# Three rotating decay buffers instead of four, and a new order of GpSimd's work, in the last stage of a four-layer network

## The chip, the cores and the metric

The kernel is one program on one core of a Trainium2 chip. Its engines are called as in the profile: PE (TensorE, matmuls), PEld (its weight loads), DVE (VectorE), ACT (ScalarE), POOL (GpSimd), SP (SyncE, which here only issues DMAs). The metric is the device time in microseconds (us), the median of three executions.

## The reference

Four layers run one after the other over x, 8 batches of 512 positions with 128 features. Each normalises x, runs one sequence mixer and one feed-forward branch, and adds their gated product: `x = x + s * silu(f)`. The change lies in the mixer of the last layer, a state-space layer with four heads. Cut to what it comes to in the kernel, for one batch and one head:

```
proj = u @ W_in                     # z, x, B, C, dt, A, trap, angles
theta = cumsum(angles * dt)
K = rope(rmsnorm(B) + B_bias, theta); Q = rope(rmsnorm(C) + C_bias, theta)
ell = cumsum(a * dt)
decay[i, j] = exp(ell[i] - ell[j])  for j <= i, else 0
S1 = (Q K^T) * g1 * decay           # g1, g2: weights of a key for its own step and the next
S2 = (Q Kprev^T) * g2 * decay
y = (S1 @ x + S2 @ xprev + D * x) * silu(z)
out = y @ W_out
```

The kernel does not cut the sequence into chunks. It forms a whole causal 512 x 512 matrix of weighted decays for each head, multiplies it by the products of keys and queries, and multiplies the result by x.

## The kernel before, in words

The phases of the network stand one behind the other, with a barrier of all engines between them. The last long one is `ssm_phase` (L2283 on), eight batches `i` of four heads `h`. Each engine has its own program, written by hand in a fixed order; semaphores tie them together. An engine that waits holds up everything behind it in its own program.

The matrix of one head lives in the tile `dec`: four strips of keys (`jk` = 0 to 3) of 512, 384, 256 and 128 columns, 1280 in all (`SPAN`). Before the change `dec` has one buffer for each head. A head goes through these steps:

- PE `spread(h)` (L2385) spreads cosines and sines. DVE `prepare(h)` makes `t2`, `t3` (L2624, L2626) and then `low` (L2636). POOL `turned(h)` (L2526, two instructions) adds `t2` and `t3` into `kq`, the turned keys and queries. PE `products(h)` (L2396) multiplies them into PSUM banks 0 to 2, all of which the next head uses again, so `products(h)` also waits for head h-1's `weigh`.
- ACT writes the decays, `exp`, into `dec` (L2504, L2506), seven instructions a head.
- POOL `steps(h)` (L2536 twice, L2542) builds `mm`, the weights of the diagonal blocks, from constants and columns alone. POOL `weighed(h)` (L2550, four instructions) multiplies the four diagonal blocks of `dec` by it.
- DVE `weigh(h)` (L2647, L2650, seven instructions) multiplies `dec` by the products in PSUM. It waits for `products(h)` and for `weighed(h)`.
- PE `outputs(pair)` (L2408) multiplies x by `dec`, for heads 0 and 1 together, later for 2 and 3.

The orders within one batch are, on DVE: prepare 0, prepare 1, weigh 0, prepare 2, weigh 1, prepare 3, weigh 2, `add_angles` of the next batch (L2578, L2580), weigh 3, `one_turn` of the next batch (L2585 to L2596; its last instruction raises the semaphore `clamp`), and `y` (L2669). On PE: products 0, products 1, products 2, outputs (0, 1), angles of the next batch (L2326), products 3, keys, queries and gates of the next batch (L2326, six passes), means (L2338), outputs (2, 3). ACT takes the gates of the next batch (L2456) after the decays of head 3. POOL begins a batch when `clamp` is raised.

Of the kernel before, what the change touches and what calls it, by code (L numbers as in the profile page):

```python
# [13 lines left out]
ACT = mybir.ActivationFunctionType  # L14
AX = mybir.AxisListType

B, T, C = 8, 512, 128
# [946 lines left out]
SPAN = 2 * T + 256  # L964
# [1320 lines left out]
def ssm_phase(nc, K):  # L2285
# [3 lines left out]
    H = 4  # L2289
    TWO_PI_HI, TWO_PI_LO = 6.28125, float(2 * np.pi - 6.28125)  # L2290
    MAGIC = 1.5 * 2.0 ** 23
    Q_, K_ = 0, 1
    with ExitStack() as ctx:
        S = sems(nc, ctx, "ss", "dx bcps ang pj2 xt sq ms std rs norm at th n n1 c1 c2 clamp "
                 "sin abs cos cosm turn yz sps s z0 z0sb z1 z1sb")
# [5 lines left out]
        sq, xt, th = sb("sq", 2, T), sb("xt", NB, 256), sb("th", 3, T)  # L2301
        dtb, ellb, low = sb("dtb", 2, T), sb("ellb", H, T), sb("low", 2, NB, 128)
        tb, t2, t3 = sb("tb", 2, T), sb("t2", 2, 2, T), sb("t3", 2, 2, T)
        kq, dec = sb("kq", 2, 2, T), sb("dec", H, SPAN)
        mm, own = sb("mm", H, NB, 128), sb("own", NB, 128)
        y = sb("y", 2, T)
        block = ctx.enter_context(nc.Block())
# [16 lines left out]
        def _(pe):  # L2324
# [41 lines left out]
            def turn(i):  # L2366
                pe.wait_ge(S["yz"], i)
                pe.wait_ge(S["z1sb"], i + 1)
                for j in range(NB):
                    last = pe.matmul(ps[:, 5 + j // 2, (j % 2) * 256:(j % 2) * 256 + 256],  # L2370
                                     XN[:, i * T + j * 128:i * T + (j + 1) * 128],
                                     W("in")[:, 256:512], start=True, stop=True)
                last.then_inc(S["pj2"], 1)
                if i:
                    out(i - 1)
                pe.wait_ge(S["norm"], i + 1)
                pe.wait_ge(S["cosm"], i + 1)
                pe.wait_ge(S["sin"], i + 1)

                def spread(h):  # L2380

                    if h:
                        pe.wait_ge(HD["t2"][h - 1], i + 1)
                    for n in range(2):
                        last = pe.matmul(ps[:, 3 + n, :], cst(("spread", "spread_sin")[n])[:, h * 128:(h + 1) * 128],  # L2385
                                         th[:, 1 + n, :],
                                         start=True, stop=True)
                    last.then_inc(HD["cps"][h], 1)

                def products(h):  # L2390
                    pe.wait_ge(HD["turned"][h], i + 1)
                    if h:
                        pe.wait_ge(HD["a"][h - 1], i + 1)
                    for jk in range(NB):
                        at, n = KEYS_AT[jk], T - 128 * jk
                        last = pe.matmul(ps[:, at // T, at % T:at % T + n], kq[:, h % 2, K_, jk * 128:(jk + 1) * 128],  # L2396
                                         kq[:, h % 2, Q_, jk * 128:T], start=True, stop=True)
                    last.then_inc(HD["qk"][h], 1)

                def outputs(pair):  # L2400

                    for h in pair:
                        pe.wait_ge(HD["a"][h], i + 1)
                    for jk in range(NB):
                        at, n = KEYS_AT[jk], T - 128 * jk
                        for h in pair:
                            r = slice(64 * (h % 2), 64 * (h % 2) + 64)
                            last = pe.matmul(ps[r, 5 + h // 2, jk * 128:T], xt[:, jk, h * 64:(h + 1) * 64],  # L2408
                                             dec[:, h, at:at + n], start=False,
                                             stop=(jk == NB - 1), skip_group_check=True)  # L2410
                            if jk == NB - 1:
                                last.then_inc(HD["y"][h], 1)

                spread(0)

                pe.wait_ge(S["xt"], i + 1)
                for n in range(2):
                    pe.matmul(ps[:, 5 + n, :], dx[:, n * 128:(n + 1) * 128], XN[:, i * T:(i + 1) * T],
                              start=True, stop=False, skip_group_check=True)
                spread(1)  # L2420
                products(0)
                spread(2)
                products(1)
                spread(3)
                products(2)
                outputs((0, 1))
                if i + 1 < B:
                    angles(i + 1)
                products(3)
                if i + 1 < B:  # L2430
                    keys_and_queries(i + 1)
                    gates(i + 1)
                    means(i + 1)
                outputs((2, 3))
                if i + 1 < B:
                    turned(i + 1)
# [12 lines left out]
        def _(act):  # L2449
# [25 lines left out]
            def turn(i):  # L2475
                def biased(h):

                    if h:
                        act.wait_ge(HD["t2"][h - 1], i + 1)
                    for n in range(2):  # L2480
                        last = act.activation(tb[:, n, :], bc[:, n, :], ACT.Identity,
                                              bias=W("bc_b")[:, n * H + h:n * H + h + 1])
                    last.then_inc(HD["b0"][h], 1)

                act.wait_ge(S["norm"], i + 1)
                biased(0)
                act.wait_ge(S["pj2"], i + 1)
                act.wait_ge(HD["y"][H - 1], i)
                act.activation(xt[:].rearrange("p j f -> p (j f)"), ps[:, 5:7, :].rearrange("p n t -> p (n t)"),
                               ACT.Copy).then_inc(S["xt"], 1)  # L2490
                if i:
                    finish(i - 1)
                for h in range(H):
                    if h + 1 < H:
                        biased(h + 1)

                    act.wait_ge(HD["ell"][h], 16 * (i + 1))
                    act.wait_ge(HD["low"][h], i + 1)
                    act.wait_ge(HD["y"][h], i)
                    for jk in range(NB):  # L2500
                        at, n = KEYS_AT[jk], T - 128 * jk
                        g, o = at // T, at % T
                        fall = COL[:, 3, jk, i * H + h:i * H + h + 1]
                        last = act.activation(dec[:, h, at:at + 128], low[:, h % 2, jk, :], ACT.Exp, bias=fall)  # L2504
                        if n > 128:
                            act.activation(dec[:, h, at + 128:at + n], ellb[:, h, (jk + 1) * 128:T], ACT.Exp,  # L2506
                                           bias=fall)
                    last.then_inc(HD["dec"][h], 1)
                if i + 1 < B:
                    gates_and_roots(i + 1)  # L2510
# [7 lines left out]
        def _(g):  # L2518
# [25 lines left out]
            def weighed(i, h):  # L2544
                g.wait_ge(HD["m2"][h], i + 1)
                g.wait_ge(HD["dec"][h], i + 1)
                for jk in range(NB):
                    at = KEYS_AT[jk]
                    d = dec[:, h, at:at + 128]
                    last = g.tensor_tensor(d, d, mm[:, h, jk, :], ALU.mult)  # L2550
                last.then_inc(HD["dm"][h], 1)

            for i in range(B):

                g.wait_ge(S["clamp"], i + 1)
                steps(i, 0)
                steps(i, 1)
                steps(i, 2)
                steps(i, 3)
                turned(i, 0)  # L2560
                turned(i, 1)
                weighed(i, 0)
                weighed(i, 1)
                turned(i, 2)
                weighed(i, 2)
                turned(i, 3)
                weighed(i, 3)

        @block.vector
        def _(v):  # L2570
# [30 lines left out]
            for i in range(B):  # L2601
# [38 lines left out]
                def weigh(h):  # L2640

                    v.wait_ge(HD["qk"][h], i + 1)
                    v.wait_ge(HD["dm"][h], i + 1)
                    for jk in range(NB):
                        at, n = KEYS_AT[jk], T - 128 * jk
                        g, o = at // T, at % T
                        last = v.tensor_tensor(dec[:, h, at:at + 128], ps[:, g, o:o + 128], dec[:, h, at:at + 128],  # L2647
                                               ALU.mult)
                        if n > 128:
                            last = v.scalar_tensor_tensor(  # L2650
                                out=dec[:, h, at + 128:at + n], in0=ps[:, g, o + 128:o + n],
                                scalar=COL[:, 1, jk, i * H + h:i * H + h + 1], in1=dec[:, h, at + 128:at + n],
                                op0=ALU.mult, op1=ALU.mult)
                    last.then_inc(HD["a"][h], 1)

# [373 lines left out]
```

## Time and profile before

| | us |
|---|---|
| median of 3 runs | 3899.29 (3899.13 to 3904.18) |
| the profiled execution's own time | 3899.29 |
| its span in the trace | 3897.6 |
| PE busy | 2617.6 (67%) |
| DVE busy | 2361.3 (61%) |
| ACT busy | 1796.8 (46%) |
| POOL busy | 1067.4 (27%) |

The profiled execution is the median run itself; 1.7 us of it lie outside the span. Busy time is an average over many unlike phases. `ssm_phase` covers about 3505 to 3880 us of the span, a tenth of it, and only there does the kernel change. In the page's view of the span in 40 slices these are the last four:

```profile
PE   4645354424668756964699997877666877658886
DVE  4787599983645543303555555556836999626666
POOL 0113465530044405840000004420000111106775
```

No engine is busy throughout there. What has to be read is who waits for whom.

### The profile page before, as it was taken

To read this page: it belongs to the slowest core of one execution; us is meant where nothing else is said; L and a number is where in the kernel's file an instruction comes from. 1 tells how busy PE (TensorE), PEld (TensorE's weight loads), DVE (VectorE), ACT (ScalarE), POOL (GpSimd) and SP (SyncE) were. 2 spreads that over 40 slices of the span, in tenths; PEclk is the share of its full clock that TensorE was granted. 3 is DMA by queue.
4 is the path that set the end of the run, shared out by engine and by line. 5 is a ranking of instruction groups with operands and counts; after the bars stand their busy time and mean duration, and the time that the engine had idled before them with its cause. 6 is when DMAs were issued, how large, how long until landed. Compare 5 with 4: busy or idle time off the path is not lost. (4 is left out here: it accounts for less than half of the span.)

```text
span 3897.6 us, 44766 instructions
## 1 busy us (share of the span) xinstructions
PE 2617.6 (67%) x10570; PEld 1146.5 (29%) x10570; DVE 2361.3 (61%) x6077; ACT 1796.8 (46%) x3073; POOL 1067.4 (27%) x1279
## 2 busy tenths in 40 slices
PE   4645354424668756964699997877666877658886
PEld 1211243321222234641233332322222111113332
DVE  4787599983645543303555555556836999626666
ACT  3453233313756521215321126754455999646665
POOL 0113465530044405840000004420000111106775
PEclk8766555555878866876799999988877999879998
DMA  2111764322395413231311103410002111001000
GB/s 104 43 43 43 156 108 81 55 41 74 113 131 106 79 51 72 37 46 41 89 29 29 30 20 67 80 30 0 0 12 78 38 37 36 19 16 42 28 28 33
DMA packets 341773, 210.89 MB, mean 54 GB/s; under 512 B 162009, under 2 KB 327689, under 8 KB 340874
## 3 DMA queue, kind: packets, MB, share of 16 engines
q1 hardware_dynamic: 296850, 181.75, 19.4%
q0 software_dynamic: 27904, 25.46, 4.2%
q10 hardware_dynamic: 16896, 2.36, 0.4%
q8 instruction: 38, 0.62, 0.1%
q14 instruction: 85, 0.70, 0.1%
HBM read 136.44 MB, written 62.52 MB: 51 GB/s over the span
## 5 line engine op out<-in xcount | busy, mean ns | idle before, releaser
L2095 ACT ACTIVATE ca_pw<-ca_ps,ca_mx 128x512 f32<-128x512 f32 x512 | 345.6, 686 | 52.4 <-DVE ca_mx L2121 48.6
L2121 DVE TENSOR_REDUCE ca_mx<-ca_ps 128x1 f32<-128x512 f32 x512 | 320.3, 681 | 15.1 <-PE ca_ps L2051 13.1
L1927 DVE CUSTOM_DVE_ANT_0 mx_sums<-mx_ps,w_cst 128x512 f32<-128x512 f32 (+3 forms) x512 | 220.3, 486 | 153.3 <-PE mx_ps L1905 153.3
L2051 PE MATMUL ca_ps<-ca_qs,ca_ks 128*128 128x512 bf16 x512 | 188.3, 404 | 97.1 <-ACT ca_pw L2095 73.9
L1884 PE MATMUL gm_ps<-gm_h,w_w2f 128*128 128x512 f32 x512 | 245.4, 612 | 0.0
L1705 ACT ACTIVATE ta_pw<-ta_ps,w_cst 128x1280 f32<-128x1280 f32 x128 | 166.3, 1326 | 122.9 <-PE ta_ps L1631 117.2
L1746 POOL MEMSET at_qs<- 128x2048 bf16 x4 | 7.0, 1805 | 638.2 <-POOLq L36 638.2
L1705 ACT ACTIVATE at_pw<-at_ps 128x1280 f32<-128x1280 f32 x128 | 153.9, 1236 | 57.3 <-PE at_ps L1631 57.1
L1959 ACT ACTIVATE gm_h<-gm_ps,w_w2f 128x512 f32<-128x512 f32 x64 | 44.0, 688 | 253.1 <-PE gm_ps L1884 253.1
L2040 POOL DMA_DIRECT2D GX<-ca_osb x128 | 65.0, 508 | 345.0 <-DVE ca_osb L2113 341.8
L1794 DVE TENSOR_TENSOR ta_pw<-ta_pw,w_cst 128x384 f32<-128x384 f32 x128 | 76.6, 608 | 136.6 <-ACT ta_pw L1705 135.7
L550 PE MATMUL ex_hps<-ex_xgt,ex_w 128*128 128x128 f32 x384 | 88.4, 402 | 78.1 <-ACT ex_xgt L663 78.1
L2065 PE MATMUL ca_o<-ca_pw,ca_vs 128*32 128x512 f32 x1024 | 140.0, 619 | 0.0
L2051 PEld LDWEIGHTS ca_ps<-ca_qs,ca_ks 128*128 128x128 bf16 x512 | 43.2, 97 | 310.3 <-ACT ca_pw L2095 254.6
L1794 DVE TENSOR_TENSOR at_pw<-at_pw,w_cb_f 128x384 f32<-128x384 f32 x128 | 72.7, 577 | 92.5 <-ACT at_pw L1705 92.5
L1230 ACT ACTIVATE f_h<-f_hps,w_w 128x512 f32<-128x512 f32 x64 | 44.0, 687 | 180.2 <-PE f_hps L1194 180.2
L1653 PE MATMUL ta_o<-ta_pw,ta_va 128*32 128x512 f32 (+3 forms) x1024 | 104.5, 507 | 31.9 <-POOL ta_pw L1736 31.7
L2396 PE MATMUL ss_ps<-ss_kq 128*128 128x512 f32 (+3 forms) x256 | 91.1, 506 | 47.2 <-DVE ss_dec L2647 37.6
L1254 POOL DMA_INDIRECT Acc<-f_y,f_idx x64 | 109.0, 1704 | 34.4 <-issue 18.3
L1884 PEld LDWEIGHTS gm_ps<-gm_h,w_w2f 128*128 128x128 f32 x512 | 89.3, 189 | 91.7 <-issue 91.7
L1241 POOL DMA_INDIRECT f_xg<-Xt,f_idx x64 | 76.0, 1187 | 133.4 <-DVE f_idx L1280 114.5
L542 PE MATMUL ex_tps<-w_cst,ex_xg 128*128 128x128 f32 x48 | 19.8, 412 | 135.7 <-DMA ex_xg<-Xt,ex_idx 135.7
(554 smaller groups left out, 6944.7 us busy)
## 6 DMA issues: line engine op xcount, KB each, us to landing
Pd<-s_p SPq DMA_DIRECT2D x64, 384.0 KB, 4.0
ex_w<-e_w SPq DMA_DIRECT2D x48, 256.0 KB
ta_qs<-Pd SPq DMA_DIRECT2D x192, 64.0 KB
ta_ks<-Pd SPq DMA_DIRECT2D x192, 64.0 KB
Qd<-rp_q SPq DMA_DIRECT2D x4, 2048.0 KB, 9.6
ss_ellb<-Rd SPq DMA_DIRECT2D x32, 256.0 KB, 3.3
mx_qs<-Pd SPq DMA_DIRECT2D x192, 32.0 KB
mx_ks<-Pd SPq DMA_DIRECT2D x192, 32.0 KB
```

Source lines behind the costliest of these rows:

```text
L550: last = pe.matmul(hps[:, e % EG, s, :], w1[:, e, s, :], xgt[:, e, :], start=True, stop=True)
L1254: g.indirect_dma_start(Acc, bass.IndirectOffsetOnAxis(ap=idx[:, e, c:c + 1], axis=0), y[:, e % 2, c, :], None, compute_op=ALU.add).then_in ...
L1653: last = pe.matmul(O[32 * a:32 * a + 32, g % 2, jk * 128:T], va[:, jk, h].rearrange("p d x -> p (d x)"), pw[:, h % BUF, at:at + n], start= ...
L1705: act.activation(pw[:, h % BUF, 0:SPAN], ps[:, h % 2, 0:SPAN], ACT.Exp if softmax else ACT.Square, scale=SC[0], bias=0.0 if softmax else c ...
L1794: v.tensor_tensor(three, three, keep.unsqueeze(1).to_broadcast([128, 3, 128]), keeping).then_inc(HD["kept3"][h], 1)
L1884: last = pe.matmul(mps[:, f, :], W(("h1", "h2")[n - 2])[:, j * 512 + f * 128:j * 512 + (f + 1) * 128], src[:, j, :], start=(j == 0), stop= ...
L1927: last = v.tensor_tensor_reduce(out=sums[:, u, at:at + n], in0=ps[:, u, at:at + n], in1=cst("down")[:, T - n:T], scale=-1.0, scalar=3.0e38 ...
L2051: pe.matmul(ps[:, jk, :], ks[:, h // GH % 2, h % GH, jk * 128:(jk + 1) * 128], qs[:, h // GH % 2, h % GH, :], start=True, stop=True).then_ ...
L2065: pe.matmul(O[32 * (h % GH):32 * (h % GH) + M, g % 2, :], vs[:, h % BUF, jk, :], pw[:, h % BUF, jk, :], start=False, stop=last, skip_group ...
L2095: act.activation(pw[:, h % BUF, jk, :], ps[:, jk, :], ACT.Exp, bias=mx[:, h, jk:jk + 1], accum_out=z[:, h, jk:jk + 1]).then_inc(U["exp"][j ...
L2121: v.tensor_reduce(mx[:, h, jk:jk + 1], ps[:, jk, :], AX.X, ALU.max, negate=True).then_inc(U["top"][jk], 1)
L2396: last = pe.matmul(ps[:, at // T, at % T:at % T + n], kq[:, h % 2, K_, jk * 128:(jk + 1) * 128], kq[:, h % 2, Q_, jk * 128:T], start=True, ...
```

## The change

`dec` has three buffers (`DB = 3`) of 3 x 512 columns. Head h of batch i uses buffer (4 i + h) mod 3. So ACT, before it writes the decays of a head, waits for the `outputs` of the head that had the buffer before. For heads 0 to 2 that is a head of the batch before; for head 3 it is head 0 of the same batch, so the decays of head 3 wait for `outputs((0, 1))` of that batch.

In POOL's program `steps(i, 3)` moves from the start of the batch to behind `turned(i, 3)`, `weighed(i, 1)` goes behind `turned(i, 2)`, and `weighed(i, 2)` goes behind `turned(i, 3)` and `steps(i, 3)`. All instructions stay what they were, in kind and number.

```
+    DB = 3
...
-        kq, dec = sb("kq", 2, 2, T), sb("dec", H, SPAN)
+        kq, dec = sb("kq", 2, 2, T), sb("dec", DB, 3, T)
...
-                                             dec[:, h, at:at + n], start=False,
+                                             dec[:, (i * H + h) % DB, at // T, at % T:at % T + n], start=False,
...
-                    act.wait_ge(HD["y"][h], i)
+                    act.wait_ge(HD["y"][(h + 1) % H], i + 1 if h >= DB else i)
...
                 steps(i, 0)
                 steps(i, 1)
                 steps(i, 2)
-                steps(i, 3)
                 turned(i, 0)
                 turned(i, 1)
                 weighed(i, 0)
+                turned(i, 2)
                 weighed(i, 1)
-                turned(i, 2)
+                turned(i, 3)
+                steps(i, 3)
                 weighed(i, 2)
-                turned(i, 3)
                 weighed(i, 3)
```

The other changed lines only address `dec` in the new way, on ACT, POOL and DVE.

POOL's program in the second batch, before. `ss_mm<-w_cst`, `ss_own<-w_cst` and `ss_mm<-ss_mm` are `steps`, `ss_kq` is `turned` (two instructions a head), `ss_dec` is `weighed` (four a head). The first three rows are `steps(3)`:

```order
L2536 TENSOR_TENSOR ss_mm<-w_cst,COL 128x512
L2536 TENSOR_TENSOR ss_own<-w_cst,COL 128x512
L2542 TENSOR_TENSOR ss_mm<-ss_mm,ss_own 128x512
L2526 TENSOR_TENSOR ss_kq<-ss_t 128x512 x4
L2550 TENSOR_TENSOR ss_dec<-ss_dec,ss_mm 128x128 x8
L2526 TENSOR_TENSOR ss_kq<-ss_t 128x512 x2
L2550 TENSOR_TENSOR ss_dec<-ss_dec,ss_mm 128x128 x4
L2526 TENSOR_TENSOR ss_kq<-ss_t 128x512 x2
L2550 TENSOR_TENSOR ss_dec<-ss_dec,ss_mm 128x128 x4
```

The same place of POOL's program now, from `turned` of heads 0 and 1 on (all lines are one further down):

```order
L2527 TENSOR_TENSOR ss_kq<-ss_t 128x512 x4
L2551 TENSOR_TENSOR ss_dec<-ss_dec,ss_mm 128x128 x4
L2527 TENSOR_TENSOR ss_kq<-ss_t 128x512 x2
L2551 TENSOR_TENSOR ss_dec<-ss_dec,ss_mm 128x128 x4
L2527 TENSOR_TENSOR ss_kq<-ss_t 128x512 x2
L2537 TENSOR_TENSOR ss_mm<-w_cst,COL 128x512
L2537 TENSOR_TENSOR ss_own<-w_cst,COL 128x512
L2543 TENSOR_TENSOR ss_mm<-ss_mm,ss_own 128x512
L2551 TENSOR_TENSOR ss_dec<-ss_dec,ss_mm 128x128 x8
```

Before, eight `weighed` instructions in a row are heads 0 and 1; now the eight in a row are heads 2 and 3, and two `turned` and one `steps` stand ahead of them.

## Rows read from the trace of the kernel before

**Rows 1.** Waits of six batches (3559.8 to 3830.5): us in total, times, longest us.

```profile
POOL ss_mm L2536 <- DVE ss_th L2596: 29.7, 6, 5.0
DVE ss_dec L2647 <- POOL ss_dec L2550: 28.1, 12, 4.1
```

**Rows 2.** Timeline of POOL, seventh batch: start us, us, instruction, count, idle before.

```profile
3795.73 1.04 POOL L2536 TENSOR_TENSOR ss_mm<-w_cst,COL 128x512 f32<-128x512 f32 x1
...
3799.47 2.88 POOL L2526 TENSOR_TENSOR ss_kq<-ss_t 128x512 f32<-128x512 f32 x2 [0.35 <-DVE ss_t L2626]
...
3813.44 2.89 POOL L2526 TENSOR_TENSOR ss_kq<-ss_t 128x512 f32<-128x512 f32 x2 [3.09 <-DVE ss_t L2626]
3817.23 1.70 POOL L2550 TENSOR_TENSOR ss_dec<-ss_dec,ss_mm 128x128 f32<-128x128 f32 x4 [0.90 <-ACT ss_dec L2504]
3819.77 2.89 POOL L2526 TENSOR_TENSOR ss_kq<-ss_t 128x512 f32<-128x512 f32 x2 [0.83 <-DVE ss_t L2626]
3822.99 2.62 POOL L2550 TENSOR_TENSOR ss_dec<-ss_dec,ss_mm 128x128 f32<-128x128 f32 x4 [0.33 <-ACT ss_dec L2504]
```

**Rows 3.** Timeline of DVE, seventh batch.

```profile
3815.12 0.29 DVE L2647 TENSOR_TENSOR ss_dec<-ss_ps,ss_dec 128x128 f32<-128x128 f32 x1 [1.16 <-PE ss_ps L2396]
...
3817.10 0.68 DVE L2624 SCALAR_TENSOR_TENSOR ss_t<-ss_ps,ss_tb 128x512 f32<-128x512 f32 x1
...
3820.21 0.28 DVE L2647 TENSOR_TENSOR ss_dec<-ss_ps,ss_dec 128x128 f32<-128x128 f32 x1
...
3823.12 0.69 DVE L2578 TENSOR_TENSOR ss_th<-ss_ps,ss_dtb 128x512 f32<-128x512 f32 x1 [0.86 <-PE ss_ps L2326]
...
3825.71 0.29 DVE L2647 TENSOR_TENSOR ss_dec<-ss_ps,ss_dec 128x128 f32<-128x128 f32 x1 [0.35 <-POOL ss_dec L2550]
```

**Rows 4.** Timeline of PE, seventh batch.

```profile
3811.00 4.09 PE L2396 MATMUL ss_ps<-ss_kq 128*128 128x512 f32 x8 [4.45 <-DVE ss_dec L2647]
3814.92 1.88 PE L2385 MATMUL ss_ps<-ss_th,w_cst 128*128 128x512 f32 x4
3817.32 2.39 PE L2396 MATMUL ss_ps<-ss_kq 128*128 128x512 f32 x8 [0.52 <-DVE ss_dec L2647]
3819.65 2.38 PE L2408 MATMUL ss_ps<-ss_dec,ss_xt 128*64 128x512 f32 x16
...
3822.92 2.32 PE L2396 MATMUL ss_ps<-ss_kq 128*128 128x512 f32 x8
3825.07 2.74 PE L2326 MATMUL ss_ps<-XN,w_w3a 128*128 128x512 f32 x6
```

**Rows 5.** Timeline of ACT, seventh batch.

```profile
3820.37 0.40 ACT L2504 ACTIVATE ss_dec<-ss_low,COL 128x128 f32<-128x128 f32 x1 [3.28 <-issue]
...
3822.87 1.28 ACT L2456 ACT_TABLE_LOAD   x1
3827.85 0.60 ACT L2456 ACTIVATE ss_zs<-ss_ps 128x512 f32<-128x512 f32 x1 [3.70 <-PE ss_ps L2326]
```

**Rows 6.** Windows of the seventh batch: busy by engine, PEclk (granted clock), DMA share, GB/s.

```profile
3811.00:3814.00 3.00, 3.00 (x4) 1.45 (x5) 2.96 (x5) 0.61 (x1) 0.56 (x1) 0.50 0.00 1
...
3822.00:3827.00 5.00, 5.00 (x17) 2.75 (x16) 3.75 (x8) 2.13 (x4) 3.28 (x5) 1.00 0.22 52
```

**Rows 7.** Timeline of POOL, fourth batch, head 2.

```profile
3677.64 2.88 POOL L2526 TENSOR_TENSOR ss_kq<-ss_t 128x512 f32<-128x512 f32 x2 [3.09 <-DVE ss_t L2626]
```

**Rows 8.** Timeline of PE, fourth batch, then the end of the eighth.

```profile
3675.20 4.61 PE L2396 MATMUL ss_ps<-ss_kq 128*128 128x512 f32 x8 [4.45 <-DVE ss_dec L2647]
3679.60 2.74 PE L2385 MATMUL ss_ps<-ss_th,w_cst 128*128 128x512 f32 x4
...
3688.01 2.42 PE L2396 MATMUL ss_ps<-ss_kq 128*128 128x512 f32 x8 [0.15 <-POOL ss_kq L2526]
...
3872.08 4.07 PE L2408 MATMUL ss_ps<-ss_dec,ss_xt 128*64 128x512 f32 x16 [2.24 <-DVE ss_dec L2647]
```

**Rows 9.** Timeline of DVE, the cosine step in two batches.

```profile
3703.63 0.41 DVE L2612 TENSOR_SCALAR ss_th<-ss_th 128x512 f32<-128x512 f32 x1
...
3838.43 1.19 DVE L2612 TENSOR_SCALAR ss_th<-ss_th 128x512 f32<-128x512 f32 x1
```

More of the change, by code:

```diff
@@ L2503, in turn @@
                         fall = COL[:, 3, jk, i * H + h:i * H + h + 1]
-                        last = act.activation(dec[:, h, at:at + 128], low[:, h % 2, jk, :], ACT.Exp, bias=fall)
+                        last = act.activation(dec[:, (i * H + h) % DB, g, o:o + 128], low[:, h % 2, jk, :], ACT.Exp, bias=fall)
                         if n > 128:
-                            act.activation(dec[:, h, at + 128:at + n], ellb[:, h, (jk + 1) * 128:T], ACT.Exp,
+                            act.activation(dec[:, (i * H + h) % DB, g, o + 128:o + n], ellb[:, h, (jk + 1) * 128:T], ACT.Exp,
                                            bias=fall)
@@ L2548, in weighed @@
                     at = KEYS_AT[jk]
-                    d = dec[:, h, at:at + 128]
+                    d = dec[:, (i * H + h) % DB, at // T, at % T:at % T + 128]
                     last = g.tensor_tensor(d, d, mm[:, h, jk, :], ALU.mult)
@@ L2646, in weigh @@
                         g, o = at // T, at % T
-                        last = v.tensor_tensor(dec[:, h, at:at + 128], ps[:, g, o:o + 128], dec[:, h, at:at + 128],
+                        last = v.tensor_tensor(dec[:, (i * H + h) % DB, g, o:o + 128], ps[:, g, o:o + 128], dec[:, (i * H + h) % DB, g, o:o + 128],
                                                ALU.mult)
@@ L2650, in weigh @@
                             last = v.scalar_tensor_tensor(
-                                out=dec[:, h, at + 128:at + n], in0=ps[:, g, o + 128:o + n],
-                                scalar=COL[:, 1, jk, i * H + h:i * H + h + 1], in1=dec[:, h, at + 128:at + n],
+                                out=dec[:, (i * H + h) % DB, g, o + 128:o + n], in0=ps[:, g, o + 128:o + n],
+                                scalar=COL[:, 1, jk, i * H + h:i * H + h + 1], in1=dec[:, (i * H + h) % DB, g, o + 128:o + n],
                                 op0=ALU.mult, op1=ALU.mult)
```

## The prediction

> **What bounds the kernel now.** I read the table of waits for the last stage first, then the timelines of POOL, DVE, PE and ACT over one batch side by side, then the windows for the clock. The change touches one stage of eight batches, some 45 us each, so only that stage is read.
>
> The waits say two things. DVE waits for POOL's `weighed` twice a batch: 28.1 us in six batches, 12 times [rows 1]. And POOL itself stands idle 5.0 us at the start of each batch until DVE raises `clamp` [rows 1]. POOL is thus no full engine, but some of its answers are waited for. The heads of a batch form one chain. `products(h)` needs head h-1's `weigh`, since they share PSUM banks; `weigh(h)` needs `products(h)` and `weighed(h)`; and `products(3)` is followed on PE by the next batch's keys, queries and gates, for which ACT waits (3.70 us idle at 3827.85) [rows 5]. Whatever delays `products(3)` delays the next batch by as much.
>
> What matters is where `weighed` stands today relative to its reader. For head 1 it is done long before; `weigh(1)` starts at 3815.12 and its bracket names PE, not POOL [rows 3]. For head 2 POOL does it from 3817.23 to 3818.93 [rows 2], and `weigh(2)` starts at 3820.21 without any idle time [rows 3]. Both are hidden today: 1.3 us of slack for head 2.
>
> **The change, part by part.** I walk the seventh batch with the new POOL order. Up to `turned(2)` nothing on the path changes: it starts at 3813.44 because DVE's `t2` comes then, 3.09 us after POOL fell idle [rows 2].
>
> Head 1. `weighed(1)` now stands behind `turned(2)`: 3813.44 + 2.89 = 3816.33, plus 1.70 for four instructions (the row of head 2) = 3818.03 [rows 2]. DVE starts 0.10 us after POOL ends (3822.99 + 2.62 = 3825.61, then 3825.71 [rows 2, 3]), so `weigh(1)` starts at 3818.13 instead of 3815.12, 3.0 late. It takes 1.98 (3815.12 to 3817.10 [rows 3]): 3820.11.
>
> Head 3's preparation. From the start of `prepare(3)` at 3817.10 [rows 3] to the start of `turned(3)` at 3819.77 [rows 2] it is 2.67 us. Now: 3820.11 + 2.67 = 3822.78, plus 2.89 for `turned(3)` = 3825.67.
>
> Head 2. Here the large term comes. POOL does `steps(3)` next. Today these three instructions run from 3795.73 to 3799.12 (the start of the next row less its idle time), 3.39 us [rows 2]. So 3829.06; then `weighed(2)`, 1.70: 3830.76; `weigh(2)` at 3830.86 instead of 3820.21, 10.6 late. It takes 1.98: 3832.84. `products(3)` follows a `weigh` by 0.22 (3817.10 to 3817.32 [rows 3, 4]): it starts at 3833.06 instead of 3822.92 [rows 4]. **This is a shift of 10.1 us in this batch.** In words: DVE can do `weigh(2)` only after `turned(3)` and `steps(3)`, and `turned(3)` itself needs what DVE makes before. The two engines now take turns where they worked side by side.
>
> The new chain from the start of `turned(2)` to that of `products(3)` is 19.6 us of fixed pieces; today it is 9.48 in this batch. In the fourth it is 3688.01 - 3677.64 = 10.37 [rows 7, 8], and the shift there 9.2. The eight batches lie close to these two on either side; I take 10.0 x 8 = 80 us, with 9.2 x 8 = 74 as the low end and 10.6 x 8 = 85 (the full delay of `weigh(2)`) as the high one.
>
> The clock. In today's batch PE goes from 3814.92 to 3827.8 nearly without a break, and `products(3)` runs at granted clock 1.00, 2.4 GHz, in 2.32 us [rows 4, 6]. Now PE runs `products(2)` from 3820.11 + 0.22 = 3820.33 for 2.3, `outputs` for 2.3 and the angles for about 1.0 (3821.95, where the 16 passes end, to 3822.92 [rows 4]), so it is out of work at about 3826 and stands still until 3833.06, 7 us. What a pause costs, the rows show: after an idle 4.45 us `products(1)` takes 4.09 instead of 2.39, at 0.50, 1.2 GHz [rows 4, 6], and in the fourth batch 4.61, with the four passes behind it 2.74 instead of 1.88 [rows 4, 8]. So `products(3)` pays 1.7 to 2.3 and its followers 0 to 0.9. Low end nothing, if the pause cost no clock; high end 2.3 for `products(3)`, 0.9 for its followers and 1.7 for `outputs` of heads 2 and 3, which once runs 4.07 instead of 2.38 [rows 4, 8]: 4.9. I take 2.3 x 8 = 18 us, by the row nearest in kind, the same instructions after a pause.
>
> `weigh(3)` then waits for `products(3)`, about 3833.06 + 4.5 = 3837.6. `add_angles` (3823.12 to some 3825.4 today [rows 3]) runs in the gap behind `weigh(2)` and is done before. `clamp` and the gates move with `products(3)`, so their slack against each other is kept.
>
> The third buffer. The decays of head 3 wait for `outputs((0, 1))`, now ending at 3820.33 + 2.3 + 2.3 = 3824.9 (up to 3829.7 if both run at half clock). ACT needs 2.5 for the decays (3820.37 to 3822.87 [rows 5]) and 1.28 for the table: free at 3828.7 to 3833.5. The gates it serves next come no sooner than 3837.6 + 2.7. `weighed(3)` would be done by 3834, `weigh(3)` starts at 3837.6. I cost the buffer at nothing, hidden behind POOL's delay. Without that cover it would still be small: `weigh(3)` would move by about 1.3, and `outputs((2, 3))`, which waits for the means, would hide it. Nothing lies behind SP's queue either: `ell` of head 3 is loaded a batch ahead.
>
> What the move of `steps(3)` gives back. Without it POOL reaches `turned(0)` 3.39 us sooner, but `turned(0)` already waited 0.35 for DVE's `t2` [rows 2]. Zero.
>
> One more row bears on POOL and DVE. The cosine step on DVE takes 0.41 in one batch and 1.19 in another [rows 9], each beside POOL's `steps`; PE's `spread(0)` waits for it, so 0.8 us a batch hangs on when the two meet. The Trainium skill, "SBUF — State Buffer", section "SBUF: two separate sides", says that GpSimd and some VectorE instructions share a port pair as an exclusive lock, and that the loser blocks for the whole of the other's instruction; the two durations agree. By that rule the shift of phase and the leaving of `steps(3)` could give back 0.8 x 7 = 5.5 us, a sum of 92 instead of 98. I leave it at zero in the sum.
>
> **The sum** is made against the profiled execution's own 3899.29, which is the median too: 3899.3 + 80 + 18 = 3997 us, 2.5% slower.
>
> **The rivals.**
> - The clock isn't paid: PE returns at full clock, or the slow passes are hidden. For it: the eighth batch's pauses vary in price. Against: the pause after `weigh(0)` cost clock in both batches shown, 4.09 and 4.61 [rows 4, 8], and the new one is longer. Time: 3899.3 + 80 = 3979.
> - The clock stays down until `outputs((2, 3))`: 4.9 a batch instead of 2.3. For it: the longer pause, and a second new one of 3.5 us ahead of `products(2)` (3816.80 to 3820.33). Against: in the fourth batch full speed was back behind the next four passes. Time: 3899.3 + 80 + 39 = 4018.
> - Faster: POOL's start of batch is the bound. If `turned(0)` in truth waited for POOL's `steps`, and `weighed(1)` and `weighed(2)` had slack enough in their new places, 3.39 x 8 = 27 us would go: 3872. The point from which it decides is `turned(0)`'s wait for DVE, 0.35 us, turning to none, and more than 10 us of slack ahead of `weigh(2)`, where the rows show 1.3. Nearly excluded.
> - Nothing: the stalls vanish in idle time of DVE and PE. For it: DVE is idle for POOL or PE in each batch. Against: the idle pieces beside the moved work (0.86 and 0.35 [rows 3]) are far below 10. Time: 3899.
>
> **How the numbers follow.** Forecast 3997: 0.65, with a range of its own of 3985 to 4008. No clock loss, 3979: 0.17. Clock down for longer, 4018: 0.13. Nothing: 0.02. Faster, 3872: 0.01. The rest, 0.02, is slower by a cause not seen here. The range is 3975 to 4016. Changes below 0.2% can't be told from none here. Faster 0.01, same 0.02, slower 0.97.
>
> **What the profile after would show.** `weigh(2)` (DVE, the first `ss_dec` row behind `prepare(3)`) waits some 7.5 us for POOL `ss_dec` in every batch, `weigh(1)` some 3 us with POOL as releaser; PE `products(3)` has an idle time of about 7 us ahead named after DVE, and takes 4 to 4.6 us; a batch lasts 57 us instead of 45; ACT's decays of head 3 start behind PE's `outputs` without anyone waiting for them. POOL's `turned(0)` waits some 3.7 us for DVE instead of 0.35. I am wrong if `weigh(2)` waits for PE or not at all, if the batch grows by less than 9 us, or if the decays of head 3 turn up as the releaser of POOL or DVE.

## The result and the profile after

The changed kernel takes 3997.05 us (median of 4 runs, 3987.19 to 3998.65) against 3899.21 us (3897.61 to 3904.18). The ratio is 1.0244, with a 95% interval of 1.0225 to 1.0263: slower, by 98 us. The forecast was 3997.

The profiled execution took 3990.1 us, with a span of 3988.4. Its last stage began 8.3 us earlier than in the trace of before, mostly since the feed-forward phase of layer 1, with its indirect DMAs, was shorter in this execution, though its code is the same. So I compare the stage itself, from its first DVE instruction to its last `y`. In all traces that is one number: the start of `ss_dx` and the last start of `ss_y`. Before and after, from the views of these two tiles:

```profile
L2571 DVE TENSOR_TENSOR ss_dx<-w_w3a x1: 426/426/426, 3505.5 to 3505.5; 128x256 f32<-128x256 f32 x1
L2669 DVE TENSOR_TENSOR ss_y<-ss_ps,ss_zs x8: 1224/1225/1226, 3563.1 to 3876.2; 128x1024 f32<-128x1024 f32 x8
```

```profile
L2572 DVE TENSOR_TENSOR ss_dx<-w_w3a x1: 424/424/424, 3497.2 to 3497.2; 128x256 f32<-128x256 f32 x1
L2670 DVE TENSOR_TENSOR ss_y<-ss_ps,ss_zs x8: 1224/1225/1226, 3566.1 to 3965.5; 128x1024 f32<-128x1024 f32 x8
```

The stage grew from 3876.2 - 3505.5 = 370.7 to 3965.5 - 3497.2 = 468.3 us, by 97.6. All of the loss is there.

The waits of the changed kernel in six batches (3610 to 3960; us in total, times, longest us), to set against [rows 1]:

```profile
DVE ss_dec L2648 <- POOL ss_dec L2551: 94.1, 18, 7.5
PE ss_ps L2397 <- DVE ss_dec L2648: 90.5, 19, 6.9
POOL ss_mm L2537 <- DVE ss_th L2597: 60.1, 6, 10.1
```

DVE waited for `weighed` 28.1 us in 12 waits; now it is 94.1 in 18, three a batch. POOL in turn waits 10.1 us for `clamp` at the start of a batch, instead of 5.0. It is the slow part although it has more idle time than before: what is late is its answer, not its capacity.

One batch of POOL's timeline after (start us, us, instruction), to set against [rows 2]:

```profile
3760.03 2.88 POOL L2527 TENSOR_TENSOR ss_kq<-ss_t 128x512 f32<-128x512 f32 x2 [4.75 <-DVE ss_t L2627]
3762.87 1.69 POOL L2551 TENSOR_TENSOR ss_dec<-ss_dec,ss_mm 128x128 f32<-128x128 f32 x4
3769.31 2.88 POOL L2527 TENSOR_TENSOR ss_kq<-ss_t 128x512 f32<-128x512 f32 x2 [4.75 <-DVE ss_t L2627]
...
3774.28 1.26 POOL L2543 TENSOR_TENSOR ss_mm<-ss_mm,ss_own 128x512 f32<-128x512 f32 x1
3775.50 3.35 POOL L2551 TENSOR_TENSOR ss_dec<-ss_dec,ss_mm 128x128 f32<-128x128 f32 x8
```

DVE in the same batch, the starts of `weigh(1)`, `weigh(2)` and `weigh(3)`, to set against [rows 3]:

```profile
3764.66 0.29 DVE L2648 TENSOR_TENSOR ss_dec<-ss_ps,ss_dec 128x128 f32<-128x128 f32 x1 [4.11 <-POOL ss_dec L2551]
3777.29 0.29 DVE L2648 TENSOR_TENSOR ss_dec<-ss_ps,ss_dec 128x128 f32<-128x128 f32 x1 [7.47 <-POOL ss_dec L2551]
3784.14 0.29 DVE L2648 TENSOR_TENSOR ss_dec<-ss_ps,ss_dec 128x128 f32<-128x128 f32 x1 [2.93 <-PE ss_ps L2397]
```

And PE, to set against [rows 4]:

```profile
3766.86 2.39 PE L2397 MATMUL ss_ps<-ss_kq 128*128 128x512 f32 x8 [3.48 <-DVE ss_dec L2648]
...
3779.50 4.61 PE L2397 MATMUL ss_ps<-ss_kq 128*128 128x512 f32 x8 [6.88 <-DVE ss_dec L2648]
3783.90 3.56 PE L2327 MATMUL ss_ps<-XN,w_w3a 128*128 128x512 f32 x6
```

Read the three together. On POOL `turned(2)` at 3760.03 and `weighed(1)` at 3762.87; on DVE `weigh(1)` at 3764.66 and `prepare(3)` behind it; on POOL `turned(3)` at 3769.31, `steps(3)` and `weighed(2)` at 3775.50; on DVE `weigh(2)` at 3777.29; on PE `products(3)` at 3779.50. Each starts when the one before has ended (`turned(3)` when `prepare(3)` has made its `t2` and `t3`), and the work passes from POOL to DVE and back. DVE stands idle 7.47 us while POOL runs `turned(3)`, `steps(3)` and `weighed(2)`, and PE stands idle 6.88 us for DVE. Then `products(3)` takes 4.61 us instead of 2.32, at a granted clock (the column behind POOL's) of 0.50, the lower of the two levels, 1.2 GHz:

```profile
3779.50:3785.00 5.50, 5.50 (x10) 3.17 (x11) 2.53 (x5) 0.00 (x0) 0.00 (x0) 0.50 0.00 1
```

In four of the eight batches `products(2)` is slow too (3.33 to 4.08 us), so that the pause ahead of `products(3)` is shorter there. These are the two in the fourth batch:

```profile
3710.04 4.08 PE L2397 MATMUL ss_ps<-ss_kq 128*128 128x512 f32 x8 [3.75 <-DVE ss_dec L2648]
...
3722.67 4.61 PE L2397 MATMUL ss_ps<-ss_kq 128*128 128x512 f32 x8 [5.19 <-DVE ss_dec L2648]
```

### The profile page after: what moved, and what is told of

The parts are those of the page before. It is cut to its first block and busy times, and to the rows that moved or that the text cites. A ratio compares the mean times of both kernels' runs of the same rounds, so it can differ in the third digit from the quotient of the medians.

```text
span 3988.4 us, 44766 instructions
## 1 busy us (share of the span) xinstructions
PE 2627.3 (66%) x10570; PEld 1145.0 (29%) x10570; DVE 2358.8 (59%) x6077; ACT 1796.8 (45%) x3073; POOL 1059.1 (27%) x1279
## 3 DMA queue, kind: packets, MB, share of 16 engines
q10 hardware_dynamic: 16896, 2.36, 0.4%
## 5 line engine op out<-in xcount | busy, mean ns | idle before, releaser
L2121 DVE TENSOR_REDUCE ca_mx<-ca_ps 128x1 f32<-128x512 f32 x512 | 320.6, 683 | 14.7 <-PE ca_ps L2051 12.6
L2397 PE MATMUL ss_ps<-ss_kq 128*128 128x512 f32 (+3 forms) x256 | 111.7, 598 | 120.4 <-DVE ss_dec L2648 112.6
L2527 POOL TENSOR_TENSOR ss_kq<-ss_t 128x512 f32<-128x512 f32 x64 | 92.1, 1460 | 124.9 <-DVE ss_t L2627 124.9
L2648 DVE TENSOR_TENSOR ss_dec<-ss_ps,ss_dec 128x128 f32<-128x128 f32 x128 | 36.3, 284 | 149.6 <-POOL ss_dec L2551 125.5
L2397 PEld LDWEIGHTS ss_ps<-ss_kq 128*128 128x128 f32 x256 | 62.9, 258 | 187.6 <-issue 166.3
```

The lines of the kernel that those rows point to most:

```text
L2121: v.tensor_reduce(mx[:, h, jk:jk + 1], ps[:, jk, :], AX.X, ALU.max, negate=True).then_inc(U["top"][jk], 1)
L2527: last = g.tensor_tensor(kq[:, h % 2, K_ if n == 0 else Q_, :], t2[:, h % 2, n, :], t3[:, h % 2, n, :], ALU.add)
```

## Experiments

### The order alone

The kernel before with its four buffers, and only the new order in POOL's program:

```
                 steps(i, 2)
-                steps(i, 3)
                 turned(i, 0)
                 turned(i, 1)
                 weighed(i, 0)
+                turned(i, 2)
                 weighed(i, 1)
-                turned(i, 2)
+                turned(i, 3)
+                steps(i, 3)
                 weighed(i, 2)
-                turned(i, 3)
                 weighed(i, 3)
```

> The kernel before with its four decay buffers and ACT's old wait, and only POOL's new order. Theory A (the order carries the whole cost, the third buffer none): 3997 us, as the changed kernel, within 0.3%. Theory B (the decays of head 3, held back until the outputs of heads 0 and 1, carry part of it): clearly under the changed kernel, by B's price of 1.3 us a batch about 3987 us, or less. In the trace A expects ACT's decays of head 3 to start early, and DVE's weigh(2) to wait 7.5 us for POOL all the same.

Measured: 4001.76 us, ratio to the kernel before 1.0278 (1.0261 to 1.0294). The stage takes 468.2 us (`ss_dx` at 3496.1, last `ss_y` at 3964.3), as in the changed kernel, 468.3. ACT's decays of head 3 do start early here, after 6.23 us of idle time that no `outputs` ended. The order carries all of the cost.

### The buffers alone

Three buffers, POOL's order as before:

```
-        kq, dec = sb("kq", 2, 2, T), sb("dec", H, SPAN)
+        kq, dec = sb("kq", 2, 2, T), sb("dec", DB, 3, T)
...
-                    act.wait_ge(HD["y"][h], i)
+                    act.wait_ge(HD["y"][(h + 1) % H], i + 1 if h >= DB else i)
```

> Three rotating decay buffers, POOL's order as before. Theory A: the decays of head 3 start some 2 us later (behind the outputs of heads 0 and 1), weigh(3) and clamp move by about 1.3 us, and the wait for the means hides it: 3899 us, within 0.2%. Theory B: the 1.3 us a batch come through, 3910 us.

Measured: 3894.01 us, ratio 0.9991 (0.998 to 1.0003); the stage takes 370.8 us (before 370.7). The wait is real and visible. This is a row of ACT's timeline in this kernel:

```profile
3736.34 0.40 ACT L2505 ACTIVATE ss_dec<-ss_low,COL 128x128 f32<-128x128 f32 x1 [5.57 <-PE ss_ps L2409]
```

Its releaser is now PE's `outputs`, and `weigh(3)` follows it, 1.59 us after DVE fell idle, where it waited 0.35 in [rows 3]. It costs nothing in seven batches: nobody needs `weigh(3)` that early. In the last batch no work of a next one stands between, `outputs((2, 3))` waits for `weigh(3)` alone, and from `products(3)` to the last `y` it is 10.2 us instead of 8.8: there, once, shows about the 1.3 us that the rival had in every batch.

### steps(3) back at the front

The changed kernel, with only `steps(i, 3)` put back:

```
                 steps(i, 2)
+                steps(i, 3)
                 turned(i, 0)
...
                 turned(i, 3)
-                steps(i, 3)
                 weighed(i, 2)
```

> The changed kernel with steps(3) back at the start of POOL's batch; weighed(1) and weighed(2) stay behind turned(2) and turned(3). Theory A (DVE and POOL take turns along turned(2), weighed(1), weigh(1), prepare(3), turned(3), steps(3), weighed(2), weigh(2)): one link of 3.39 us leaves the chain, so products(3) comes 6.6 us late a batch instead of 10.0, and the pause of PE is about 3.6 us instead of 7, still with 1.7 us of clock: 3899 + 8 x 8.3 = 3965 us. Theory C (steps(3) is the only harmful move): 3899 us.

Measured: 3951.1 us, ratio 1.0148 (1.0129 to 1.0167); the stage takes 422.5 us, 51.8 more than before. The mechanism holds: one link leaves the chain and nearly half of the loss goes with it, so `steps(3)` was neither harmless nor alone to blame. The time was forecast 14 us too high, though. Part of PE's timeline, fourth batch:

```profile
3701.58 4.08 PE L2397 MATMUL ss_ps<-ss_kq 128*128 128x512 f32 x8 [3.70 <-DVE ss_dec L2648]
...
3710.86 2.39 PE L2397 MATMUL ss_ps<-ss_kq 128*128 128x512 f32 x8 [1.84 <-DVE ss_dec L2648]
```

I had expected PE to idle 3.6 us ahead of `products(3)` and to pay 1.7 us of clock. But here the pause ahead of `products(2)` costs the clock (4.08 instead of 2.39), off the path, and what is slow there shortens the next pause to 1.84 us, after which `products(3)` runs at full speed. It is so in six batches; in the first and the last `products(3)` is slow, 4.09 and 3.86 us. From the start of `turned(2)` to that of `products(3)` it is 16.1 us in every batch, in all eight 51.8 more than before: 6.5 us a batch, the chain alone (6.6 expected). Without the 1.7 the forecast would have been 3952.

### weighed(1) behind turned(2)

The kernel before, one move:

```
                 weighed(i, 0)
-                weighed(i, 1)
                 turned(i, 2)
+                weighed(i, 1)
                 weighed(i, 2)
```

> The kernel before with one move in POOL's order: weighed(1) behind turned(2). Theory A: weigh(1) starts about 2.9 us late, and turned(3) and products(3) with it: 23 us in eight batches, and a pause of 3.5 us of PE ahead of products(2) that costs the clock in some batches, 0 to 1.7 us each, 6 in all: 3928 us. Theory C (weigh(1) has slack enough): 3899 us.

Measured: 3922.86 us, ratio 1.007 (1.0047 to 1.0094); the stage takes 391.5 us, 20.8 more, or 2.6 a batch. DVE's start of `weigh(1)` now has a bracket of 4.11 us with POOL `ss_dec`, where [rows 3] has 1.16 with PE. The direction and the size come out: from `turned(2)` to `products(3)` the eight batches take 22.1 us more, where I had 23, and 1.7 us come back at the end of the last batch, where `outputs((2, 3))` takes 2.38 instead of 4.07. The 6 us of clock that I had added are not there: PE stands idle 2.70 to 3.49 us ahead of `products(2)`, which takes 2.39 or 2.40 in all eight batches. This rests on the stage; the interval of the time, 18 to 37 us, leaves room for either.

### steps(3) just ahead of weighed(3)

The kernel before, one move:

```
                 steps(i, 2)
-                steps(i, 3)
                 turned(i, 0)
...
                 turned(i, 3)
+                steps(i, 3)
                 weighed(i, 3)
```

> The kernel before with one move in POOL's order: steps(3) between turned(3) and weighed(3), so that only weighed(3) stands behind it. Theory A: weighed(3), weigh(3) and clamp come 3.2 us later; the outputs of heads 2 and 3 wait for the means until after that, and ACT's sine step has 5 us of slack: 3899 us, within 0.2%. Theory C (steps(3) costs its 3.39 us wherever it stands late): 3926 us.

Measured: 3915.2 us, ratio 1.0049 (1.0032 to 1.0065); the stage takes 390.7 us, 20.0 more. My theory missed this one: I had called it hidden. A row of DVE, the start of `weigh(3)`, and two of PE say why:

```profile
3752.58 0.29 DVE L2647 TENSOR_TENSOR ss_dec<-ss_ps,ss_dec 128x128 f32<-128x128 f32 x1 [2.93 <-POOL ss_dec L2550]
...
3752.39 1.12 PE L2326 MATMUL ss_ps<-XN,w_w3a 128*128 128x512 f32 x2 [0.69 <-ACT ss_zs L2456]
3754.70 3.33 PE L2338 MATMUL ss_ps<-ss_sq,w_cst 128*128 128x512 f32 x4 [1.18 <-DVE ss_dec L2647]
```

L2338 is `means` of the next batch. It writes the PSUM banks that `weigh(3)` reads, and so it waits for `weigh(3)`. I had looked for who waits for `outputs((2, 3))` and had overlooked this reader. In the trace before, `weigh(3)` of the seventh batch starts at 3825.71 [rows 3] and, with the 1.98 us of a `weigh`, ends at 3827.7; `means` starts at 3829.51: 1.8 us of slack, not 5. Here `weigh(3)` starts 5.77 us behind `products(3)` (3746.81), where it was 2.79: 3.0 late. The 1.2 that the slack does not cover are PE's idle 1.18 us in the last row. `means` itself is slower by 1.4 (3.33 instead of 1.95, at a granted clock of 0.59 in that stretch) and the `outputs` behind it by 0.3 (2.67 instead of 2.37). That makes 2.9, and from `products(3)` to the next `turned(2)` it is 38.5 us in six batches instead of 35.5. In the first batch the same two pauses of PE, 0.69 and 1.17 us, stand ahead of `means`, which takes 1.98 at full speed, and the loss is 0.9. More than half of the price of this late wait is the clock.

### Spare matmuls in the pause of the changed kernel

```
                     angles(i + 1)
+                pe.wait_ge(HD["t2"][3], i + 1)
+                for _ in range(6):
+                    project(i, 3, W("in")[:, 512:640])
                 products(3)
```

The three new lines stand behind the condition of `angles(i + 1)` and not inside it, so they run in all eight batches, not in seven as the expectation has it.

> The changed kernel with six spare matmuls of 128x512 on PE, into a PSUM bank that is written anew afterwards, in the pause ahead of products(3) of seven batches. They take about 5.5 of the 5 to 7 us of idle time. If the clock is what makes products(3) take 4.6 us there, it takes 2.4 now at granted clock 1.00, the six passes behind it 2.74, and 7 x 2.3 = 16 us go: 3981 us. If the slow passes have another cause, or are hidden, the time stays at 3997 or rises by the overshoot of the spare work.

Measured: 3976.65 us, ratio to the kernel before 1.0209 (1.0193 to 1.0225). Each taken against the kernel before that was measured with it, that is 81 us more instead of the changed kernel's 98; the stage takes 448.6 us instead of 468.3. PE's timeline:

```profile
3705.02 6.28 PE L2327 MATMUL ss_ps<-XN,w_w3a 128*128 128x512 f32 x14
3713.03 2.40 PE L2397 MATMUL ss_ps<-ss_kq 128*128 128x512 f32 x8 [1.73 <-DVE ss_dec L2651]
3715.26 2.74 PE L2327 MATMUL ss_ps<-XN,w_w3a 128*128 128x512 f32 x6
```

The angles and the spare work fill 6.28 us, and `products(3)` and its followers run at 2.40 and 2.74 us. Added work made the kernel faster, by 17 us in the medians and 19.7 in the stage. From `products(3)` to the next `turned(2)` seven batches take 246.0 us instead of 264.3, 2.6 less a batch; in the last batch `products(3)` is still slow (4.09) and 1.2 us go. Some 2 of the 18 us are no clock of these passes: PE's `spread(0)` waited 0.73 to 0.89 us for the cosine step in the last three batches of the changed kernel and waits 0.15 or 0.16 here. That leaves 2.3 us a batch for the clock, as in the sum. The chain itself did not change: `products(3)` still comes 12.6 us behind `products(2)`.

### Spare matmuls in the pause of the kernel before

```
                 spread(2)
+                pe.wait_ge(S["s"], i)
+                for _ in range(4):
+                    project(i, 7, W("in")[:, 512:640])
                 products(1)
```

> The kernel before with four spare matmuls of 128x512 on PE, into a bank that is free then, in the 4.45 us pause ahead of products(1) of each batch. If the clock alone makes products(1) take 4.0 to 4.6 us instead of 2.4, it takes 2.4 now, and up to 1.9 us a batch go, less what PE's later waits take back (products(2) had waited 0.5 us for DVE after it): 3884 to 3887 us. Rival: DVE and POOL set the pace anyway, 3899 us.

Measured: 3885.74 us, ratio 0.9972 (0.9957 to 0.9986); the stage takes 360.6 us (`ss_dx` at 3507.2, last `ss_y` at 3867.8), 10.1 less. A row of `products(1)`:

```profile
3760.55 2.40 PE L2396 MATMUL ss_ps<-ss_kq 128*128 128x512 f32 x8 [1.02 <-DVE ss_dec L2650]
```

So the old pause, too, cost the clock because PE stood still in it; 1.3 us a batch come out of it, less than the 1.4 to 2.2 that `products(1)` itself gains, since what follows then waits for POOL (0.98 us ahead of `products(2)`).

### weighed(0) ahead of turned(1)

The same reading of the chain, used for a gain. In the kernel before, `weighed(0)` stands behind `turned(1)`, which waits for DVE, while DVE waits for `weighed(0)`:

```
                 turned(i, 0)
-                turned(i, 1)
                 weighed(i, 0)
+                turned(i, 1)
                 weighed(i, 1)
```

`turned(i, 2)`, `weighed(i, 2)`, `turned(i, 3)`, `weighed(i, 3)` follow as before.

> The kernel before with weighed(0) ahead of turned(1) in POOL's order. DVE waits 4.12 us for weighed(0) in each batch, which stands behind turned(1) and turned(1) behind DVE's t2. Theory A (the same reading of the chain, used for a gain): weighed(0) comes 2.7 us sooner, turned(1) 1.9 later, products(1) starts 2 us sooner after a pause of PE of 2.4 instead of 4.45 us, so that the clock may stay up (1.7): 2 to 3.7 us a batch, 3870 to 3883 us. Rival: turned(1), 1.9 us later, holds products(1) back and nothing is gained: 3899 us.

Measured: 3866.62 us, ratio 0.9925 (0.9912 to 0.9939): faster than both kernels, by 29 us and 130 us; the stage takes 343.0 us. The gain is 3.6 us a batch, where 2 to 3.7 were expected. The fifth batch on DVE and on PE, and `products(1)` of the third:

```profile
3705.33 0.29 DVE L2647 TENSOR_TENSOR ss_dec<-ss_ps,ss_dec 128x128 f32<-128x128 f32 x1 [1.83 <-POOL ss_dec L2550]
...
3707.73 2.42 PE L2396 MATMUL ss_ps<-ss_kq 128*128 128x512 f32 x8 [2.36 <-POOL ss_kq L2526]
...
3624.34 3.77 PE L2396 MATMUL ss_ps<-ss_kq 128*128 128x512 f32 x8 [2.36 <-POOL ss_kq L2526]
```

`weigh(0)` waits 1.83 us instead of 4.12. PE's pause ahead of `products(1)` is 2.36 us instead of 4.45, and in this batch `products(1)` takes 2.42: the granted clock is 1.00 over the whole of it. Seven batches have this pause, of 2.35 or 2.36 us: in four the clock is kept, in three it still falls (3.46 to 4.07 us). In the fourth batch the pause is 1.63 and the clock is kept. The rival, that `turned(1)` takes the place of the wait, is right in that the releaser's name is now POOL's `ss_kq`, and wrong in the size.

### The same with three buffers

```
-        kq, dec = sb("kq", 2, 2, T), sb("dec", H, SPAN)
+        kq, dec = sb("kq", 2, 2, T), sb("dec", DB, 3, T)
```

> The order of the kernel with weighed(0) ahead of turned(1), with the three rotating decay buffers. In the changed kernel POOL's delay covered the wait for the third buffer; here nothing does. Theory A (the wait still ends inside the slack of the means): as with four buffers, 3867 us, within 0.3%. Theory B (without cover head 3's decays, held back until the outputs of heads 0 and 1, delay weighed(3), weigh(3) and the means): 1 to 2 us a batch, 3875 to 3883 us.

Measured: 3870.03 us, ratio 0.993 (0.9909 to 0.995), the same as with four buffers within the intervals. ACT waits 4.13 us for `outputs` ahead of head 3's decays, uncovered by any delay of POOL's. The profiled stage is 346.7 us against 343.0, one execution each. Of these 3.7 us 3.0 lie in the last batch, from `products(3)` to the last `y` (10.0 instead of 7.1): `weigh(3)` starts 1.3 us later behind `products(3)`, about as with the buffers alone, and `outputs((2, 3))`, which waits for it, takes 4.06 instead of 2.38. In the other seven batches the wait is free to within a few tenths of a microsecond each.

## Why the prediction was right, point by point

- **The chain.** From `turned(2)` to `products(3)` it said 19.6 us; it is 19.47 or 19.48 in every batch (3760.03 to 3779.50 above). In the kernel before the same stretch took 9.00 to 10.37 us, 77.1 in the eight batches; 155.8 less 77.1 is 78.7, where the sum had 80. Both moves are in it: `weighed(1)` alone costs 21 us, `steps(3)` back at the front takes 46 us off.
- **The clock.** It said 2.3 us a batch. `products(3)` took 4.61 in six batches and 3.83 and 4.08 in two, 16.7 us more than before in all; its followers took 2.74 to 3.56 instead of 2.74, together 2.8 more; and `outputs((2, 3))` of the last batch 4.54 instead of 4.07. So 20 against the 18 of the sum. Taken away by spare work the clock was worth 2.3 a batch. The rival without a price of the clock had the kernel 80 us slower, and the kernel with spare matmuls is 81 us slower. The rival at 4018 did not occur, as `outputs((2, 3))` ran at 2.37 again in seven batches. What the sum did not have is that the new pause ahead of `products(2)` costs the clock in half of the batches. It lies off the path: `products(3)` starts by the chain, 19.47 us behind `turned(2)`, all the same.
- **The third buffer.** It was costed at nothing, and by itself the buffer measures 0.9991; only the last batch shows a price, 1.4 us, and in the changed kernel POOL's delay covers it there too (`weigh(3)` waits for PE, as in the others). But the reason given was incomplete. I wrote that `outputs((2, 3))`, waiting for the means, would hide a delay of `weigh(3)` by 1.3 us. `means` itself waits for `weigh(3)`, with 1.8 us of slack; 1.3 fits, 3.0 does not, as the experiment with `steps(3)` ahead of `weighed(3)` showed. In the changed kernel `weigh(3)` ends at about 3786.1 and `means` starts at 3789.16, so the step did not bear on the number.
- **What the move gives back.** Zero was right: `turned(0)` waits 3.71 us for DVE, and 5.12 in later batches, where it waited 0.35.
- **The cosine step.** I left at zero what its meeting with POOL's `steps` might give. It took 0.44 to 0.78 us in five batches and 1.33 to 1.48 in three, where it had been 1.2 in six. PE's `spread(0)` waits behind it 0.17 and 0.18 us in two batches and 0.73 to 0.89 in three, where it was 0.59 to 0.69 in six: 1 us back in all. When the step takes 1.33 us it starts at 3798.07, while POOL runs an instruction of `steps` from 3797.85 to 3799.12, and ends at 3799.40, 0.28 behind POOL's; in each of the slowed batches it ends 0.27 to 0.29 us behind the POOL instruction that it meets. The Trainium skill, "SBUF — State Buffer", section "SBUF: two separate sides", has the loser of the shared port wait for the whole of the other's instruction. These ends agree with that, but no run here took the meeting away by itself, so it stays argued.
- **A row named wrongly.** I said that `weigh(1)` would wait some 3 us; its bracket is 4.11, as the 1.16 that DVE had waited for PE there belongs to the same idle time. The shift is 3.

The forecast median met the measured one to 0.1 us; that is luck beyond the mechanism. The terms were 80 and 18 against 78.7 and 20, less 1 for the cosine step; their errors nearly cancel in the stage's 97.6. And runs of one kernel differ by more than the 0.1: 3987.19 to 3998.65.

## What to carry to other kernels

When two engines feed each other in turns, an in-order program costs by what stands ahead of the awaited answer, not by how busy the engine is: take the awaited instruction, list what its engine does before it, and look whether one of those waits for the engine that is waiting. A move is free only up to the slack of the nearest reader, and that includes readers who only want the buffer back (here `means`, for its PSUM banks). After each shift on paper, look at the pause it makes on PE and at the pauses behind it: a slow burst off the path costs nothing and shortens the next pause, while one on the path is paid in full. It need not be paid only once: in the fourth batch of the changed kernel `products(1)`, `(2)` and `(3)` are all slow (3.81, 4.08 and 4.61 us).

## What the runs showed of the hardware that I had not expected

- Six spare matmuls a batch made the changed kernel 17 us faster (19.7 in the stage), and four a batch made the kernel before 11 us faster (10.1 in the stage), with nothing else changed: a granted clock of 0.50 after a pause was a larger cost than the work that avoids it.
- The length of a pause did not settle whether the clock fell. After 2.35 or 2.36 us `products(1)` took 2.42 us in four batches and 3.46 to 4.07 in three. After 3.48 or 3.49 us `products(2)` of the changed kernel took 2.39 in three batches, and 3.33 and 3.49 in the last two.
- The price of a pause could not be added for each pause by itself. After a slow burst behind a 3.70 us pause, PE ran at full speed behind the following pause of 1.84 us; in the changed kernel a slow burst behind 3.75 us was followed by a pause of 5.19 and by another slow one. Adding 1.7 us a batch for it overstated the experiment with `steps(3)` at the front by 14 us.
- The clock also fell at a stretch with short pauses of 0.69 and 1.18 us, at 3754.70 with 0.59 granted, where `means` took 3.33 us instead of 1.95, and did so in six of seven batches. What made it fall there, no run tells.
